# A two-layer graph kernel: longer rows and another order of the first loads, and a new order of the last turn

## The edit

The host gives x as groups with the sequence index first (128 rows, each with the four batches' 384 values one after another), and each weight matrix with the three 128-row parts side by side in one row. A weight is loaded in rows of 4,608 bytes in place of 1,536; the first two x tiles come in one transfer with rows of 3,072 bytes; all of layer 0's W_lin is the second transfer, ahead of the other two x tiles. The three low parts of that W_lin are made on GpSimd, `first_linears` has a new order, and the copies on ScalarE and the statistics on VectorE are reordered to suit. In the last turn the bias products of batch 3 stand ahead of the scores, one residual is split in two, batch 2's relu is done on ScalarE and its addition of x on GpSimd, and for batches 2 and 3 the scaling by ln_a is written into the PSUM bank in place of z.

```diff
@@ -11,7 +11,7 @@
-    BATCHES, S, H = x.shape
+    BATCHES, S, H = out.shape
     LAYERS = W_left.shape[0]
     GROUP = 4
     GROUPS = BATCHES // GROUP
@@ -44,7 +44,7 @@
     def group_of(t):
         return t % GROUPS
-    x_g = x.rearrange("(g b) s h -> g s b h", b=GROUP)
+    x_g = x
     out_g = out.rearrange("(g b) s h -> g s b h", b=GROUP)
     adj_g = adj.rearrange("(g b) i j -> g i b j", b=GROUP)
     adjT_g = adj_turned.rearrange("(g b) j i -> g j b i", b=GROUP)
@@ -157,7 +157,6 @@
         x0_loaded = sems("x0_loaded", GROUP)
         x1_loaded = sems("x1_loaded", GROUP)
-        lin0_loaded = sems("lin0_loaded", CH)
         raw_loaded = sems("raw_loaded", len(WEIGHTS))
         bias_loaded = sem("bias_loaded")
         vec_loaded = sem("vec_loaded")
@@ -223,6 +222,8 @@
         out_shifted = sem("out_shifted")
         out_shifted_dve = sem("out_shifted_dve")
         out_done = sem("out_done")
+        out_rectified = sem("out_rectified")
+        out_done_pool = sem("out_done_pool")
         eps_ready = sem("eps_ready")
         exp_set = sem("exp_set")
         root_set = sem("root_set")
@@ -236,34 +237,28 @@
         ROWS = 16 * 3
-        OUT_PARTS = ((out_done, 1, 0, 0, 2), (out_done, 2, 0, 2, 4), (out_done, 3, 1, 0, 2), (out_done, 4, 1, 2, 3),
+        OUT_PARTS = ((out_done, 1, 0, 0, 2), (out_done, 2, 0, 2, 4), (out_done, 4, 1, 0, 2), (out_done_pool, 1, 1, 2, 3),
                      (out_done, 5, 1, 3, 4))
         @block.sync
         def _(sp):
             def load_raw(n):
                 layer, m = WEIGHTS[n]
-                sp.dma_start(w_raw[:, n % RAWS], (W_left, W_right, W_lin_turned)[m][layer].rearrange(
-                    "(c p) h -> p c h", p=128)).then_inc(raw_loaded[n], 16)
-            def load_x0(b):
-                sp.dma_start(x_in[0][:, b, :], x_g[0][:, b]).then_inc(x0_loaded[b], 16)
+                sp.dma_start(w_raw[:, n % RAWS],
+                             (W_left, W_right, W_lin_turned)[m][layer]).then_inc(raw_loaded[n], 16)
             def load_adj(g):
                 sp.dma_start(adjT[:, g], adjT_g[g]).then_inc(adj_loaded[g], 16)
                 sp.dma_start(adj_in[:, g], adj_g[g]).then_inc(adj_loaded[g], 16)
-            def load_lin0(c):
-                sp.dma_start(w_raw[:, 0, c], W_lin_turned[0][c * 128:(c + 1) * 128, :]).then_inc(lin0_loaded[c], 16)
-            load_x0(0)
-            load_x0(1)
-            load_lin0(0)
-            load_lin0(1)
-            load_x0(2)
-            load_lin0(2)
-            load_x0(3)
+            def load_x0(first, end):
+                sp.dma_start(x_in[0][:, first:end, :], x_g[0][:, first:end]).then_inc(x0_loaded[first], 16)
+            load_x0(0, 2)
+            load_raw(0)
+            load_x0(2, 3)
+            load_x0(3, 4)
             load_raw(1)
             load_raw(2)
             for b in range(GROUP):
@@ -360,6 +355,16 @@
                         i += 1
                 mm.then_inc(project_mm, 1)
+            def last_bias():
+                pe.wait_ge(project_lo, blocks_done(LAST, 3, 2))
+                pe.wait_ge(const_base, 6)
+                pe.wait_ge(bias_hi, 1)
+                pe.wait_ge(bias_lo, 1)
+                for half in (HI, LO):
+                    pe.matmul(linear_bank(LAST, GROUP - 1)[:, 0:H], mean_of_rows[:, :], bias_half[half][:, :],
+                              start=(half == HI), stop=False)
             def linear(t, b, turn_within=None):
                 layer, g = layer_of(t), group_of(t)
                 n = WEIGHTS.index((layer, LIN))
@@ -370,8 +375,6 @@
                         pe.wait_ge(project_lo, blocks_done(t, 4))
                     elif b == 2:
                         pe.wait_ge(linear_full, GROUP * t + 1)
-                    elif b == 3:
-                        pe.wait_ge(project_lo, blocks_done(t, 3, 2))
                 elif t > 0:
                     if b < 2:
                         pe.wait_ge(ctx_normed_act, 2 * (t - 1) + b + 1)
@@ -380,22 +383,12 @@
                     else:
                         pe.wait_ge(linear_full, GROUP * t + b - 1)
                 own_bias = (t, b) == (LAST, GROUP - 1)
-                if own_bias:
-                    pe.wait_ge(const_base, 6)
-                    pe.wait_ge(bias_hi, 1)
-                    pe.wait_ge(bias_lo, 1)
-                    for half in (HI, LO):
-                        pe.matmul(linear_bank(t, b)[:, 0:H], mean_of_rows[:, :], bias_half[half][:, :],
-                                  start=(half == HI), stop=False)
                 i = 0
                 for hs, ws in PASSES:
-                    if i == 2 * CH and turn_within is not None:
+                    if i == CH and turn_within is not None:
                         x_turn(*turn_within)
                     if t == 0 and ws == HI:
                         wait_hT(t, hs, b)
-                    elif t == 0:
-                        pe.wait_ge(lin0_lo[2], 1)
                     if b == 0 and n != 0 and (hs, ws) != (LO, HI):
                         pe.wait_ge((weight_hi, weight_lo)[ws][n], parts(n))
                     for c in range(CH):
@@ -417,28 +410,28 @@
                 product(0, HI, LO, 0)
                 pe.wait_ge(weight_hi[0], 2)
                 product(0, HI, HI, 1)
+                x_turn(0, 1)
                 wait_hT(0, LO, 0)
                 product(0, LO, HI, 0)
                 product(0, LO, HI, 1)
-                wait_hT(0, HI, 1)
-                product(1, HI, HI, 0, start=True)
-                product(1, HI, LO, 0)
-                product(1, HI, HI, 1)
+                pe.wait_ge(weight_hi[0], 3)
+                product(0, HI, HI, 2)
+                product(0, LO, HI, 2)
                 pe.wait_ge(lin0_lo[1], 1)
                 product(0, HI, LO, 1)
+                wait_hT(0, HI, 1)
+                for c in range(CH):
+                    product(1, HI, HI, c, start=(c == 0))
+                product(1, HI, LO, 0)
                 product(1, HI, LO, 1)
+                pe.wait_ge(lin0_lo[2], 1)
+                product(0, HI, LO, 2, stop=True).then_inc(linear_mm, 1)
+                product(1, HI, LO, 2)
+                x_turn(0, 2)
                 wait_hT(0, LO, 1)
-                product(1, LO, HI, 0)
-                product(1, LO, HI, 1)
-                pe.wait_ge(weight_hi[0], 3)
-                for b in range(2):
-                    product(b, HI, HI, 2)
-                x_turn(0, 2)
-                for b in range(2):
-                    product(b, LO, HI, 2)
-                pe.wait_ge(lin0_lo[2], 1)
-                for b in range(2):
-                    product(b, HI, LO, 2, stop=True).then_inc(linear_mm, 1)
+                for c in range(CH):
+                    mm = product(1, LO, HI, c, stop=(c == CH - 1))
+                mm.then_inc(linear_mm, 1)
             def score_part(t, u, b, c):
@@ -509,9 +502,7 @@
             warm(WARM)
             x_turn(0, 0)
-            warm(2)
-            x_turn(0, 1)
-            warm(1)
+            warm(3)
             first_linears()
             linear(0, 2, turn_within=(0, 3))
             linear(0, 3)
@@ -558,6 +549,7 @@
                 if k == 1:
                     context(LAST, 0)
                     context(LAST, 1)
+            last_bias()
             scores(LAST, 1)
             scores(LAST, 2)
             linear(LAST, 3)
@@ -578,7 +570,7 @@
                 act.activation(w[HI][:, layer, m], w_raw[:, n % RAWS], ACT.Copy).then_inc(weight_hi[n], 1)
             def first_linear_weight(c):
-                act.wait_ge(lin0_loaded[c], 16)
+                act.wait_ge(raw_loaded[0], 16)
                 act.activation(w[HI][:, 0, LIN, c], w_raw[:, 0, c], ACT.Copy).then_inc(weight_hi[0], 1)
             def x_turn(g, b):
@@ -659,17 +651,23 @@
                 act.activation(z[group_of(t)][:, b, :], context_bank(t, b)[:, 0:H], ACT.Identity,
                                bias=c_shift[:, b:b + 1], scale=c_inv[:, b:b + 1]).then_inc(ctx_normed_act, 1)
+            def rectify(t, b):
+                g = group_of(t)
+                act.wait_ge(out_shifted_dve, GROUP * g + b + 1)
+                act.activation(z[g][:, b, :], z[g][:, b, :], ACT.Relu).then_inc(out_rectified, 1)
             touch_root()
             x_square_root(0, 0, 1)
             x_square_root(0, 1, 2)
             first_linear_weight(0)
             x_turn(0, 0)
             first_linear_weight(1)
+            first_linear_weight(2)
             x_turn(0, 1)
             x_square_root(0, 2, 3)
-            first_linear_weight(2)
+            x_square_root(0, 3, 4)
             x_turn(0, 2)
-            x_square_root(0, 3, 4)
             x_turn(0, 3)
             weight(1)
             weight(2)
@@ -750,6 +748,7 @@
             linear_with_bias(LAST, 3)
             context_square(LAST, 2)
             context_square(LAST, 3)
+            rectify(LAST, 2)
         @block.vector
         def _(dve):
@@ -794,7 +793,7 @@
             def x_statistics(g, b):
```

(45 more changed lines are left out.)

## What the kernel has to compute

```python
h = max(layernorm(x), 0)
for l in range(2):
    u_left  = h @ (h @ W_left[l].T).T / sqrt(384)
    u_right = h @ (h @ W_right[l].T).T / sqrt(384)
    u = u_left * triu(adj, 0) + u_right * triu(adj, 1).T
    e = exp(u) * adj
    attention = e / (sum(e, axis=2) + 1e-10)
    ctx = attention @ (h @ W_lin[l].T + b_lin[l])
    h = relu((ctx - mean(ctx)) / (std(ctx, ddof=1) + 1e-3) * ln_a[l] + ln_b[l])
out = x + h
```

## Baseline

| | |
|---|---|
| time, median of 3 (lowest, highest) | 124.79 us (124.61, 137.12) |
| the profiled execution's own time | 124.87 us |
| its span (cores 122.3 to 123.1) | 123.1 us |
| TensorE busy | 114.0 us, 93% |
| VectorE busy | 94.0 us, 76% |
| ScalarE busy | 61.9 us, 50% |
| GpSimd busy | 8.3 us, 7% |
| share of the chain that ended last | PE 82%, DVE 6%, DMA 4%, ACT 3%, issue 2% |
| read from and written to HBM | 6.95 MB, 1.57 MB |
| granted TensorE clock, mean of each core | 0.982 to 0.994 |

### Profiler output for the unedited kernel

How to read it: one execution, slowest core, us unless ns; L and a number is a source line. 1 busy time by engine, 2 the same in 40 slices (tenths; PEclk the granted TensorE clock), 3 DMA queues, 4 the chain that set the end, 5 groups by cost and what they waited for, 6 DMA issues and landing times.

```text
span 123.1 us, 1889 instructions; the slowest of 8 cores (122.3 to 123.1 us)
## 1 busy us (share of the span) xinstructions
PE 114.0 (93%) x680; PEld 103.9 (84%) x680; DVE 94.0 (76%) x226; ACT 61.9 (50%) x129; POOL 8.3 (7%) x23
## 2 busy tenths in 40 slices
PE   4969999999999999999999999999999999999900
PEld 4959888878988877999988778999999999998700
DVE  0748589989967569774899998655969989687792
ACT  4154547586937315747436557527556222732610
POOL 5020000000000030000000110000011100110030
PEclk9999999999999999999999999999999999999997
DMA  3899967679500000000000000000000030300303
GB/s 109 161 266 324 308 138 198 130 145 293 192 3 0 5 0 0 0 0 0 0 5 0 0 0 0 0 0 5 0 0 3 0 128 12 121 0 0 128 0 128
DMA packets 8184, 8.63 MB, mean 70 GB/s; under 512 B 1264, under 2 KB 8176, under 8 KB 8176
## 3 DMA queue, kind: packets, MB, share of 16 engines
q1 hardware_dynamic: 8176, 8.52, 24.8%
HBM read 6.95 MB, written 1.57 MB: 69 GB/s over the span
## 4 chain that ended last, share of the span: by engine, by line
PE 82%; DVE 6%; DMA 4%; ACT 3%; issue 2%; SPq 1%; POOL 0%
PE bank L358 39%; PE bank L402 17%; PE bank L447 13%; PE bank L506 6%; DMA w_raw<-_L_gnn_W_lin_turned_dram 4%; PE bank L410 3%; PE bank L325 2%; PE bank L308 2%; DVE z L972 2%; DVE z L962 1%; ACT hT L586 1%; DVE nT L841 1%; SPq L250 1%; ACT hT_full L643 0%; DVE u_sum L884 0%
## 5 line engine op out<-in xcount | busy, mean ns | idle before, releaser
L358 PE MATMUL bank<-hT,w 128*128 128x512 f32 (+1 forms) x270 | 53.7, 351 | 0.0
L358 PEld LDWEIGHTS bank<-hT,w 128*128 128x128 f32 x270 | 43.3, 188 | 6.3
L402 PE MATMUL bank<-w,hT 128*128 128x384 f32 x126 | 24.8, 343 | 0.1
L623 ACT ACTIVATE nT<-bank 128x512 fp32r<-128x512 f32 (+1 forms) x30 | 15.2, 511 | 16.6 <-PE bank L358 16.6
L402 PEld LDWEIGHTS bank<-w,hT 128*128 128x128 f32 x126 | 21.7, 188 | 0.6 <-ACT hT L586 0.6
L841 DVE TENSOR_TENSOR nT<-bank,nT 128x512 fp32r<-128x512 f32 (+1 forms) x30 | 17.2, 579 | 5.2 <-ACT nT L623 4.9
L447 PE MATMUL bank<-nT,hT 128*128 128x256 f32 x144 | 19.0, 285 | 0.2 <-DVE nT L841 0.2
L447 PEld LDWEIGHTS bank<-nT,hT 128*128 128x128 f32 x144 | 18.1, 191 | 0.7 <-DVE nT L841 0.6
L629 ACT ACTIVATE h_lin<-lin_full 128x384 fp32r<-128x384 f32 x15 | 7.8, 525 | 8.5 <-DVE lin_full L847 8.3
L506 PE MATMUL bank<-h_lin,expT 128*128 128x386 f32 (+1 forms) x48 | 10.2, 342 | 0.2 <-ACT h_lin L634 0.2
L847 DVE TENSOR_TENSOR lin_full<-bank,bias_row 128x384 f32<-128x384 f32 x15 | 8.2, 550 | 2.0 <-PE bank L402 2.0
(11 more groups left out here) (73 smaller groups left out, 117.5 us busy)
## 6 DMA issues: line engine op xcount, KB each, us to landing
x_in<-in_x_dram SPq DMA_DIRECT2D x8, 192.0 KB, 8.1
w_raw<-in_L_gnn_W_left_dram SPq DMA_DIRECT2D x2, 576.0 KB, 9.0
w_raw<-in_L_gnn_W_right_dram SPq DMA_DIRECT2D x2, 576.0 KB, 10.6
out_dram<-z SPq DMA_DIRECT2D x3, 384.0 KB, 2.5
w_raw<-_L_gnn_W_lin_turned_dram SPq DMA_DIRECT2D x3, 192.0 KB, 5.5
w_raw<-_L_gnn_W_lin_turned_dram SPq DMA_DIRECT2D x1, 576.0 KB, 12.3
adjT<-in_adj_turned_dram SPq DMA_DIRECT2D x2, 256.0 KB, 7.1
adj_in<-in_adj_dram SPq DMA_DIRECT2D x2, 256.0 KB, 8.0
```

The source lines that it names most:

```text
L358: mm = pe.matmul(project_bank(k, first, end), w[ws][:, layer, m, o, c * 128:(c + 1) * 128], hT[g][hs][:, o, first * S:end * S], start=(i = ...
L402: mm = pe.matmul(linear_bank(t, b)[:, 0:H], hT[g][hs][:, c, b * S:(b + 1) * S], w[ws][:, layer, LIN, c, :], start=(i == 0 and not own_bias ...
L623: act.activation(nT[HI][:, c, first:end, m, :], project_bank(k, first, end).rearrange("p (b i) -> p b i", i=S), ACT.Copy).then_inc(project ...
```

## Measured

Run time went up by 1.8%.

The kernel with the change takes 126.97 us (median of six runs, 126.53 to 127.56) against 124.78 us: a ratio of 1.0175, interval 1.0141 to 1.021. It is slower, by 2.2 us; whether by more than 2% the interval leaves open.

What follows compares the result with a forecast made beforehand. TensorE's nearly gapless chain from about 14 to 109 us was taken to bound the kernel, leaving start and end to change: 124.8 - 0.7 (start) - 0.45 (end) = 123.65 us. Predicted 123.6 us, range 122.3 to 124.8.

Steps and rivals of the forecast that it cites:

- the start passes through to the end: Between about 14 and 109 us TensorE has hardly a gap, so what the start wins or loses reaches the end.
- All of W_lin at 6.4 us, 0.7 us earlier than the first part before: Start: longer rows and two issues in place of four land all of W_lin at 6.4 us; worth 0.7 us.
- I take the same 8.8 us: Start: from W_lin's landing to the first projections little changes, so the time stays 8.8 us.
- tile 0's products: Start, behind W_lin's landing: TensorE has these products to fill in, so the 8.8 us stays; no separate size.
- The end, 0.45 us: Last turn: batch 2's residual leaves VectorE, freeing about 0.35 us; split residual and moved bias products add about 0.1 us.
- a cost of 0.1 us: Last turn: the split residual and the moved bias products "add about 0.1 us", counted within the end's worth of 0.45 us.
- The strongest way to the other side: one late W_lin transfer, 125.5 us: Start: at old rates the single W_lin transfer lands near 8.3 us, 1.2 us late, giving 125.5 us; no separate chance.

## Review

### Why the prediction was wrong

The forecast was 123.6 us, 1.2 us less than before; the kernel takes 126.97 us, 2.2 us more. The main cause of the loss is TensorE's start: ahead of its first linear products it has too little to do, and then it works at about half its speed on some of the eight cores. With six more warming products, and no other edit, the kernel took 1.0008 of the time of the kernel before, where the changed kernel took 1.0175 in the first measurement and 1.0143 in a second one, on another chip than the warming run's, and in its profile no core had slow products any more. Under it lie a longer chain of work and later data, which also make the idling. Point by point:

- **That the start passes through to the end.** Right. From the first projection to the end of the span the cores took 107.11 to 107.35 us before and 106.47 to 106.78 us after, whatever the start did (a core's first projection began anywhere from 15.10 to 18.30 us).
- **All of W_lin at 6.4 us, 0.7 us earlier than the first part before.** Wrong in size and sign. On the slowest core it landed at 7.60 us (before, the first part at 7.11 us on the slowest core, and earlier on the seven others, whose copies began at 5.51 to 6.83 us), on the others at 7.05 to 7.45 us. The core moved 171 GB/s in the first 7 us and not 148, so the bytes were faster, but the transfer is complete only with its last byte, among other transfers' traffic. Issued at 1.23 us and not at 1.70, its 576 KB took 6.37 us where the 192 KB had taken 5.42 us. No row gave the 6.4 us: at 148 GB/s the 983 KB due alone take until 6.6 us, and before, the first part landed only when 1,036 KB had moved and 590 were due. The two issues stand in place of five for the same bytes, not of four. The step cost 0.5 us where 0.7 us were to be won.
- **"I take the same 8.8 us" from the landing to the projections.** This step failed most: on the slowest core it is 10.70 us and not 8.84, of which 0.7 us is the order of work and 1.1 us TensorE's speed (the next point). On cores whose TensorE ran at full speed it is 9.54 us from the start of ScalarE's copy, against 8.82 us on the slowest core before: tile 1's transposes, which ran during the wait for W_lin, now come after a product that needs GpSimd's low part, and tiles 1, 2 and 3 then follow one another through VectorE and ScalarE. GpSimd took 1.01 us for a low part that took VectorE 0.56 us. The Trainium skill, page "GPSIMD Engine Reference", section 3.1, gives 1.96 for the ratio of the two in a float32 addition of 2,048 elements. Here, in a subtraction of 384 elements a partition, it is 1.8. The prediction had filled the wait with tile 0's products, and not followed tiles 1 and 2 behind them.
- **TensorE's speed.** No term of the sum had it. On the slowest core the projections began at 18.30 us, where the landing and 9.54 us would give 17.16 us: 1.14 us are left. The granted clock was 0.50 from 9 to 12 us (1.2 GHz of 2.4), after idle times of 0.77 and 1.07 us with nine short operations between. The Trainium skill, page "TensorE: Matmul & The Clock Gate", Part 1, says that the array's clock is gated to one of two levels by how busy the array has lately been; this core's trace agrees, with 0.50 and 1.00, and so does the run with more warming products, in which the eight cores' twelve products took 2.35 to 2.37 us and not up to 4.19 us, as in a second profile of the changed kernel. The two other slow cores of the first profile read 1.00 throughout, and there the durations alone show it: six warming instructions took 1.49 us in place of 0.83 us. Up to 10 us they show only such long durations, so too little work at the start is as much a candidate as idle time in it. On the slowest core the three terms, 0.49, 0.72 and 1.14 us, are the start's 2.35 us. Since a launch ends with its slowest core, three slow cores of eight are enough.
- **The x pair in one transfer.** It was named as one of the new loads, with no cost. VectorE's first statistics began at 4.07 to 5.38 us and not at 3.15 to 3.89 us. That is where the first idle time of TensorE comes from. With W_lin in three parts behind the pair, in the old order of work, its first part was there at 5.76 to 6.34 us and the kernel was no faster than with one transfer (0.9991 and 0.9996 of the kernel before). On its five latest cores the chain of waits led back to the pair, on the three others to the third x tile, which landed at 9.3 to 9.5 us. With all first loads put back and the new order of work kept, the first statistics began at 3.38 to 4.01 us, no core of the profile had slow products beyond the first few, and the ratio was 0.9985. Whether splitting the pair alone gives it back was not tried.
- **The end, 0.45 us.** Right in mechanism, small in size: 0.65 us. Batch 3's c_den follows its epsilon by 0.53 us where it was 0.99 us, now that batch 2's residual is off VectorE (0.46 us). Batch 2's epsilon already stood 0.36 us nearer to the first projection, probably by the moved bias products and the split residual, which the prediction had booked as a cost of 0.1 us; that was not run apart. About 0.18 us more were spent from the end of the last residual to the end of the span.
- **The strongest way to the other side: one late W_lin transfer, 125.5 us.** The right place and the wrong amount. W_lin's lateness brought 0.5 us of the 1.2 us set down for it, and the rest of the slowest core's loss came from the order of work and TensorE's speed.

How the parts share the loss is known only in part. The changed kernel is at 1.0143 of the kernel before; with the old order of work and the new loads at 0.9996; with the old loads and the new order at 0.9985; with both old at 0.9904. In every one of the ten executions of the changed kernel, one to five cores had a mean granted clock under 0.98; with the old order of work, or with more warming products, none had in ten executions each, with the old loads one core in two of ten. So each of these edits takes away all or most of the falls of the granted clock. Slow operations, in the profiles, went only with the old loads (beyond the first few) and with the warming: with the old order of work three of eight cores still had slow transposes (0.85 us in place of 0.49 us) and products (3.5 to 3.6 us in place of 2.8 us), at a granted clock of 1.00. With the more warming products 1.0% is left to the run with both put back; of that the longer chain (0.7 us of 126) is over half, and later data the likely rest.

Two things more stay open. The run with both put back is 0.96% faster than the kernel before, where the end's 0.65 us is 0.5%; whether the longer rows of the later weights or a change in the spread between cores gave the rest was not separated, and the kernel before was not profiled on that chip. And it isn't shown what decides which cores fall to half speed: in the first profile core 4 idled for 0.85 and 0.98 us and kept full speed, core 5 idled for 0.77 and 1.07 us and lost it.

### What to carry to other kernels

Work that fills a wait on a transfer isn't free to be moved behind it: besides its own time it keeps TensorE at work, and in a short kernel on eight cores a half-speed stretch on one core is paid in full. Before a change to the first loads or the first products, write down for TensorE each idle time up to its steady work, and follow not only the tile at the head of the chain but the next ones through every engine's order. Merging two transfers that are used one after the other gives fewer and longer rows, and the first tile then waits for the second.

### What the runs showed of the hardware

- More bytes in the same time, and the first needed pieces later: 171 GB/s against 148 in the first 7 us (153 to 193 against 146 to 160 over the eight cores), while the first x tile could be used 0.2 to 1.8 us later, core by core. The whole of W_lin was there earlier: at 7.05 to 7.60 us, where the copy of its last part had begun at 8.76 to 9.63 us before.
- The column of the granted clock does not show all slow stretches. On core 7 of the changed kernel it is 1.00 up to 13 us, but tile 1's transposes took 0.81 us in place of 0.49 us and the first three products 1.63 us. The first 18 instructions of warming took 4.21 us on most cores, 0.23 us each, and 6 of the later ones took 0.83 us, 0.14 us each, both at a column of 1.00. Durations of like operations are the better sign.
- Full speed can be lost and can also be late. Core 5 of the changed kernel did six warming instructions in 0.83 us and then, after 1.07 us of idling, twelve products in 3.04 us; cores 3 and 7 took 1.49 us for the same six.
- The kernel before differed by 1% between the first measurement and the chips of the experiments (124.78 against 126.06 and 125.95 us), so an expectation in microseconds is worth little unless the kernel before runs beside it.
